# GpSimd's row transfers in five stages of a graph network: waiting for TensorE's products two groups ahead, in place of waiting for their own landings

## The edit

The waits for landings inside the batches go. In their place each transfer of a stage calls `passed(c)`, which lets GpSimd wait, at the first column of each group, until TensorE's semaphore of that stage stands at the group's number less LEAD = 2. The signal and the group differ by stage: `d_freed` and 14 columns in tables, front's `xh2_done` and 4 lookups in front (the lookups of `got_d` count on from those of `got_s`, so 392 lookups run beside 98 groups of nodes), `xh1_done` and 4 in own_projection, gat1's `xh2_done` and 4 in gat1, `freed` and 3 in high_digit. The waits for the store in tables, and each stage's last wait for all landings, stay.

```diff
-def gather_static(nc, table, index, out, arrived, columns=range(T), landed=None, batch=BATCH):
-
-    for i, c in enumerate(columns):
-        if landed is not None and i and i % batch == 0:
-            nc.gpsimd.wait_ge(arrived, 16 * (landed + i))
+def gather_static(nc, table, index, out, arrived, columns=range(T), passed=None):
+
+    for c in columns:
+        if passed is not None:
+            passed(c)
         nc.gpsimd.indirect_dma_start(out=out[:, c, :], out_offset=None, in_=table,
...
+LEAD = 2
+
+
+def beside(pool, signal, each, last):
+
+    def passed(c):
+        m = c // each - LEAD
+        if c % each == 0 and 0 < m <= last:
+            pool.wait_ge(signal, m)
+    return passed
...
-            if u == U // 2:
-                pool.wait_ge(arrived[k % 2], 16 * (U * (k // 2) + u))
+            passed(c)
...
-                fetch(pool)
+                fetch(pool, beside(pool, d_freed, U, NB - 1))
...
-        def look_up(pool):
-            gather_static(nc, net.TAB, src_u, got_s, looked_s, landed=0, batch=U)
-            gather_static(nc, net.TAB, dst_u, got_d, looked_d, landed=0, batch=U)
+        def look_up(pool, turned):
+            each = S
+            gather_static(nc, net.TAB, src_u, got_s, looked_s, passed=beside(pool, turned, each, NG))
+            later = beside(pool, turned, each, NODE_GROUPS)
+            gather_static(nc, net.TAB, dst_u, got_d, looked_d, passed=lambda c: later(T + c))
...
-                gather_static(nc, net.T1, src_u, Y, rows1_in, landed=0)
+                gather_static(nc, net.T1, src_u, Y, rows1_in, passed=beside(pool, projected, S, NG))
...
-                scatter_static(nc, net.J1, place, packed, moved, landed=0)
+                scatter_static(nc, net.J1, place, packed, moved, passed=beside(pool, projected, S, NG))
...
-                gather_static(nc, net.T2, q_u, Y, rows2_in, landed=0)
+                gather_static(nc, net.T2, q_u, Y, rows2_in, passed=beside(pool, counted, HU // 2, T // HU))
```

More of the change, by code:

```diff
@@ L465, in _, with scatter_static, fetch_target_rows @@
                 nc.tensor.matmul(ps[:, 0:1], net.earlier[:, :], r[:, 0:1, 0], start=True, stop=True).then_inc(r_carried, 1)
-BATCH = 8
-def gather_static(nc, table, index, out, arrived, columns=range(T), landed=None, batch=BATCH):
-    for i, c in enumerate(columns):
-        if landed is not None and i and i % batch == 0:
-            nc.gpsimd.wait_ge(arrived, 16 * (landed + i))
+def gather_static(nc, table, index, out, arrived, columns=range(T), passed=None):
+    for c in columns:
+        if passed is not None:
+            passed(c)
         nc.gpsimd.indirect_dma_start(out=out[:, c, :], out_offset=None, in_=table,
                                      in_offset=bass.IndirectOffsetOnAxis(ap=index[:, c:c + 1], axis=0)).then_inc(arrived, 16)
[L480 to L484, removed]
+def scatter_static(nc, table, index, rows, done, columns=range(T), passed=None):
+    for c in columns:
+        if passed is not None:
+            passed(c)
         nc.gpsimd.indirect_dma_start(out=table, out_offset=bass.IndirectOffsetOnAxis(ap=index[:, c:c + 1], axis=0),
                                      in_=rows[:, c, :], in_offset=None, bounds_check=EP - 1, oob_is_err=False).then_inc(done, 16)
-def fetch_target_rows(nc, net, pool, table, index, ring, arrived, stored):
+LEAD = 2
[5 more added lines that the diff above has]
+    return passed
+def fetch_target_rows(nc, net, pool, table, index, ring, arrived, stored, passed):
     rows = net.XD.rearrange("(p t) d -> p t d", t=T)
@@ L699, in _ @@
             def _(pool):
-                on_pool(pool)
+                on_pool(pool, freed)
             @block.vector
@@ L1125, in _ @@
                 def _(pool):
-                    on_pool(pool)
+                    on_pool(pool, xh2_done)
             @block.sync
@@ L1671, in phase_edges_and_attention @@
             phase_tables(nc, net, packed, place, src_u, dst_u,
-                         lambda pool: fetch_target_rows(nc, net, pool, inp["x"], dst_u, xd_ring, xd_arrived, xd_stored))
-        def look_up(pool):
-            gather_static(nc, net.TAB, src_u, got_s, looked_s, landed=0, batch=U)
-            gather_static(nc, net.TAB, dst_u, got_d, looked_d, landed=0, batch=U)
+                         lambda pool, passed: fetch_target_rows(nc, net, pool, inp["x"], dst_u, xd_ring, xd_arrived, xd_stored, passed))
+        def look_up(pool, turned):
[3 more added lines that the diff above has]
+            gather_static(nc, net.TAB, dst_u, got_d, looked_d, passed=lambda c: later(T + c))
             pool.wait_ge(looked_s, 16 * T)
@@ L1686, in phase_edges_and_attention, with fetch_sources, move_and_turn_back @@
             Y = sb("gat1_rows", [P, T, WA])
-            def fetch_sources(pool):
-                gather_static(nc, net.T1, src_u, Y, rows1_in, landed=0)
+            def fetch_sources(pool, projected):
+                gather_static(nc, net.T1, src_u, Y, rows1_in, passed=beside(pool, projected, S, NG))
                 pool.wait_ge(rows1_in, 16 * T)
             phase_own_projection(nc, net, fetch_sources)
-            def move_and_turn_back(pool):
-                scatter_static(nc, net.J1, place, packed, moved, landed=0)
+            def move_and_turn_back(pool, projected):
+                scatter_static(nc, net.J1, place, packed, moved, passed=beside(pool, projected, S, NG))
                 pool.wait_ge(moved, 16 * T)
@@ L1701, in phase_edges_and_attention, with fetch_rows @@
             Y = sb("gat2_rows", [P, T, WA])
-            def fetch_rows(pool):
-                gather_static(nc, net.T2, q_u, Y, rows2_in, landed=0)
+            def fetch_rows(pool, counted):
+                gather_static(nc, net.T2, q_u, Y, rows2_in, passed=beside(pool, counted, HU // 2, T // HU))
                 pool.wait_ge(rows2_in, 16 * T)
@@ L1713, in move @@
                     pool.wait_ge(loaded2, 16)
-            phase_attend_rows(nc, net, 1, Y, lambda pool: None, move)
+            phase_attend_rows(nc, net, 1, Y, lambda pool, projected: None, move)
         phase_segments(nc, net, packed, got_s, got_d)
@@ L1815, in _ @@
             def _(pool):
-                fetch(pool)
+                fetch(pool, c.sem["xh1_done"][0])
             @block.sync
@@ L1908, in _ @@
                 nc.gpsimd.tensor_copy(at[:, :], net.first_end[:, :]).then_inc(copied, 1)
-                on_pool(pool)
+                on_pool(pool, xh2_done if first_layer else None)
                 for m in range(NG):
```

## The program it belongs to

```python
edge_index = jnp.stack([src, dst])
h = jnp.maximum(_layernorm(x, axis=-1), 0.0)
x = x + _L0_gnn_ref(h, edge_index, edge_attr_16, W1, ..., W2, ...)   # two gat_conv
...
def gat_conv(x, src, dst, edge_attr, W, att_src, att_dst, W_edge, att_edge, bias):
    ...
    xh = (x @ W).reshape(N, H, C)
    alpha = leaky_relu(a_src[src_f] + a_dst[dst_f] + a_edge, NEG_SLOPE)
    ...
    out = jax.ops.segment_sum(xh[src_f] * alpha[..., None], dst_f, num_segments=N)
    return out.reshape(N, H * C) + bias
```

## Where the time went without the edit

| | us |
|---|---|
| median of 3 runs (6315.4 to 6319.56) | 6319.4 |
| the profiled execution, its own time | 6320.36 |
| its span | 6318.5 |
| GpSimd busy | 3713.9 (59% of the span) |
| VectorE busy | 4195.7 (66%) |
| TensorE busy | 3490.4 (55%) |
| ScalarE busy | 2932.1 (46%) |

### Its profile

The page is one execution under the profiler, slowest core; times in us unless marked ns, Lnnn a source line. Parts: engine busy times, 40 slices in busy tenths (PEclk is TensorE's granted clock), DMA queues, the critical chain, the costliest instruction groups (busy, mean ns, idle before and its releaser), DMA issues. The chain is left out here.

```text
span 6318.5 us, 75199 instructions
## 1 busy us (share of the span) xinstructions
PE 3490.4 (55%) x17463; PEld 2423.7 (38%) x17463; DVE 4195.7 (66%) x16010; ACT 2932.1 (46%) x7129; POOL 3713.9 (59%) x3700
## 2 busy tenths in 40 slices
PE   0525774625430000577777766888699984444443
PEld 0423553625420000344444434656466653343222
DVE  7359996519563697799999987777366654454332
ACT  1945775312200122566667656777466662232110
POOL 0655666656656467653544436666576617676777
PEclk9868998766665555798899988999899995656666
DMA  2224664535412366333544435555244437665333
GB/s 66 77 86 148 200 202 128 172 93 145 116 35 45 93 175 168 105 112 95 111 109 101 108 85 188 187 190 178 86 133 136 133 105 239 190 197 159 121 120 102
DMA packets 512369, 827.34 MB, mean 131 GB/s; under 512 B 108999, under 2 KB 193843, under 8 KB 510796
## 3 DMA queue, kind: packets, MB, share of 16 engines
q1 hardware_dynamic: 396011, 629.55, 30.7%
q0 software_dynamic: 115936, 193.21, 13.6%
HBM read 382.25 MB, written 452.03 MB: 132 GB/s over the span
## 5 line engine op out<-in xcount | busy, mean ns | idle before, releaser
L3038 POOL DMA_INDIRECT gcn_ring<-GT,gcn_index x588 | 587.4, 999 | 199.1 <-issue 170.8
L3139 DVE SCALAR_TENSOR_TENSOR gcn_acc<-gcn_acc,cont,gcn_ring 128x128 f32<-128x128 f32 x588 | 204.5, 348 | 563.9 <-DMA gcn_ring<-GT,gcn_index 562.9
L1575 POOL DMA_INDIRECT light_ring<-C,light_s_u x392 | 383.5, 978 | 327.7 <-DVE light_acc L1618 219.9
L485 POOL DMA_INDIRECT J<-packed,sort_place x392 | 421.8, 1076 | 186.2 <-issue 114.3
L3221 PE MATMUL gcn_psA<-ident,gcn_h 128*128 128x128 f32 x588 | 155.7, 416 | 598.2 <-DVE gcn_h L3142 597.7
L3188 ACT ACTIVATE gcn_hT<-gcn_psA 128x512 f32<-128x512 f32 x147 | 87.8, 597 | 696.8 <-PE gcn_psA L3221 696.4
L3221 PEld LDWEIGHTS gcn_psA<-ident,gcn_h 128*128 128x128 f32 x588 | 100.3, 208 | 636.5 <-DVE gcn_h L3142 636.5
L1418 ACT ACTIVATE tail_h<-tail_x,tail_nmr,tail_std 128x128 f32<-128x128 f32 x784 | 320.7, 483 | 8.6 <-DVE tail_nmr L1349 8.6
L2292 POOL DMA_INDIRECT out<-source_x,source_own_u x196 | 193.7, 988 | 211.9 <-DVE source_x L2378 160.6
L1469 PE MATMUL tail_psT<-ident,tail_h 128*128 128x128 f32 x784 | 144.0, 314 | 266.5 <-ACT tail_h L1418 266.5
L476 POOL DMA_INDIRECT got_s<-TAB,src_u x196 | 207.0, 1056 | 140.3 <-issue 59.5
(11 more groups left out here) (635 smaller groups left out, 13216.4 us busy)
## 6 DMA issues: line engine op xcount, KB each, us to landing
T<-front_t SPq DMA_DIRECT2D x196, 272.0 KB, 2.1
C<-light_acc SPq DMA_DIRECT2D x147, 256.0 KB
source_c<-C SPq DMA_DIRECT2D x147, 256.0 KB
GT<-source_r SPq DMA_DIRECT2D x147, 256.0 KB, 2.3
gcn_own<-GT SPq DMA_DIRECT2D x147, 256.0 KB
RC<-gcn_own SPq DMA_DIRECT2D x147, 256.0 KB
RG<-gat_rows SPq DMA_DIRECT2D x98, 264.0 KB
front_x<-in_x SPq DMA_DIRECT2D x98, 256.0 KB
```

Source lines behind the costliest of these rows:

```text
L485: nc.gpsimd.indirect_dma_start(out=table, out_offset=bass.IndirectOffsetOnAxis(ap=index[:, c:c + 1], axis=0), in_=rows[:, c, :], in_offset ...
L1575: nc.gpsimd.indirect_dma_start(out=ring[:, n % RING, j, :], out_offset=None, in_=tables[h], in_offset=bass.IndirectOffsetOnAxis(ap=index[: ...
L3038: nc.gpsimd.indirect_dma_start(out=ring[:, n % RING, j, :], out_offset=None, in_=net.GT[i], in_offset=bass.IndirectOffsetOnAxis(ap=index[: ...
L3139: nc.vector.scalar_tensor_tensor(out=acc[:, n % 2, j, :], in0=before, scalar=net.cont[:, c:c + 1], in1=ring[:, n % RING, j, :], op0=ALU.mu ...
```

## A guess before measuring

GpSimd's waits for its own landings were taken to set the end of four stages, VectorE that of tables. Terms 58.7 + 44.7 + 31.7 + 35.4 = 170.5 us off 6320.4 gave 6149.9, predicted 6149; own range 6132 to 6170, 8-in-10 range 6132 to 6200.

## Timing with the edit

Change in run time: -2.7%.

The changed kernel takes 6144.93 us in the median of 4 runs (6140.91 to 6149.61), beside 6317.4 us for the kernel before (6310.98 to 6319.56, 4 runs): a ratio of 0.9729, with a 95% interval of 0.9712 to 0.9746. The profiled execution took 6145.34 us, with a span of 6143.5.

What follows compares the result with a forecast made beforehand.

Steps and rivals of the forecast that it cites:

- Front: In front, 26 landing waits go and SP becomes the last at the barrier; gain 58.7 us.
- The reserve: In front, GpSimd through at about 1059, SP at the barrier at 1060.2: about 1 us in hand.
- The 37 moved lookups: In front, 37 lookups now run beside VectorE at 1.049 us instead of 0.94, costing 3.9 us.
- own_projection: In own_projection, 24 landing waits go, 45.8 us; the first new wait costs 1.1 us; gain 44.7 us.
- gat1: In gat1, 64.7 us of landing waits go, 33.0 us of standing still before the 13th scatter comes; gain 31.7 us.
- high_digit: In high_digit, 37.5 us of landing waits go, no new wait holds, moved gathers cost 2.1 us; gain 35.4 us.
- tables: In tables, VectorE's picking sets the end and GpSimd is 33 us ahead; gain 0.
- Front stays GpSimd's: Rival, chance 0.14: in front each lookup costs 0.1 us more, front ends 39 us later than forecast; 6187 us.
- Back-pressure: Rival, chance 0.07: unlanded transfers pile up where DMA engines are busy; only quiet stretches gain, 26 us; 6293 us.
- The waits are not what holds GpSimd: Rival, chance 0.02: the waits' time goes on to something unseen; 6319 us.
- Slower than before: Rival, chance 0.03: lookups take VectorE's time in front; at 2 us more per group, 6345 us.

Runs made afterwards that it cites:

- front_landing: The changed kernel, but front's lookups wait for their own landings again, 14 at a time; 6210.95 us, ratio to before 0.9827.
- lead0: The changed kernel with LEAD = 0 in place of 2, so GpSimd is paced by TensorE without a lead; 6182.19 us, ratio to before 0.978.
- free: The changed kernel with LEAD = T: no waits for TensorE or own landings in the five stages except each stage's last; 6120.44 us, ratio to before 0.9685.
- Gat1_landing: The changed kernel, but gat1's scatters wait for their own landings again, 8 at a time, not for TensorE; 6182.49 us, ratio to before 0.9791.
- three_landing: The changed kernel, but tables, own_projection and high_digit wait for their landings again (14, 8 and 8 at a time); 6238.7 us, ratio to before 0.9878.
- got_d_later: The changed kernel, but the 196 lookups of got_d and their copy stand behind own_projection's gathers; 6404.71 us in one run.
- batch_before: The changed kernel without TensorE waits; own_projection, gat1 and high_digit wait, per batch of 8, for the last but one batch's landing; 6115.56 us, ratio to before 0.9687.

## Looking back

### Why the prediction was right

**Front.** Forecast 58.7, measured 59.0. SP became the last, as forecast, and the lookups' means (1039 and 1044 ns) stayed under the 1.05 us that I allowed. The reserve was mis-sized: I expected GpSimd through at 1059, 1 us ahead of SP, and it was 4.5 us ahead. The 37 moved lookups stand in the sum at 3.9 us, and `got_d`'s 196 did take 4.0 us more (204.6 for 200.6). The step at fault leaves `got_s`'s 196 as they were; without the waits they took 3.3 us less (203.7 for 207.0); what makes them quicker isn't shown. With the waits back, front_landing has both totals of before again. The groups before, and then in front_landing:

```profile
L476 POOL DMA_INDIRECT got_s<-TAB,src_u x196 | 207.0, 1056 | 140.3 <-issue 59.5 <-POOLq L1668 41.4 <-DMA got_s<-TAB,src_u 39.4
L476 POOL DMA_INDIRECT got_d<-TAB,dst_u x196 | 200.6, 1024 | 92.8 <-issue 59.7 <-DMA got_d<-TAB,dst_u 33.1
```

```profile
L473 POOL DMA_INDIRECT got_s<-TAB,src_u x196 | 207.0, 1056 | 163.6 <-POOLq L1684 65.9 <-issue 59.3 <-DMA got_s<-TAB,src_u 38.5
...
L473 POOL DMA_INDIRECT got_d<-TAB,dst_u x196 | 200.9, 1025 | 93.3 <-issue 59.6 <-DMA got_d<-TAB,dst_u 33.7
```

SP sets the stage's end, so this miss doesn't show in the gain. The reserve hid more than half of lead0's wait.

**own_projection.** Forecast 44.7, measured 44.2. The new waits took 2.8 us where I had 1.1, and SP's wait is 56.5 for the 56 forecast.

**gat1.** Forecast 31.7, measured 29.5. The waiting came out as worked out: idle time before the scatters fell from 71.9 + 56.5 = 128.4 to 97.0, by 31.4, with one wait of 33.5 for the 33.0 forecast. The term that I left at nothing is the scatters' own time: 213.5 us in total before, 215.3 now, 219.2 in free. Cut where VectorE's work in the stage ends but for the mended row (1673, 1569 and 1571 us), the scatters beside VectorE and then those behind it read, before, now and in free:

```profile
L485 POOL DMA_INDIRECT J<-packed,sort_place x133 | 152.1, 1144 | 96.4 <-DMA J<-packed,sort_place 56.6 <-issue 39.8
L485 POOL DMA_INDIRECT J<-packed,sort_place x63 | 61.4, 974 | 32.0 <-issue 16.7 <-DMA J<-packed,sort_place 15.3
```

```profile
L482 POOL DMA_INDIRECT J<-packed,sort_place x147 | 167.6, 1140 | 82.1 <-issue 48.3 <-PE gat_psS L2237 33.8
L482 POOL DMA_INDIRECT J<-packed,sort_place x49 | 47.6, 972 | 14.9 <-issue 14.9
```

```profile
L482 POOL DMA_INDIRECT J<-packed,sort_place x171 | 194.9, 1140 | 55.9 <-issue 55.9
L482 POOL DMA_INDIRECT J<-packed,sort_place x25 | 24.3, 973 | 7.6 <-issue 7.6
```

A scatter takes 1.14 us beside VectorE (TensorE and ScalarE work there too) and 0.97 behind it in all three. What grows is the number beside it, from 133 to 147 and 171: 14 x 0.17 = 2.4 us and 38 x 0.17 = 6.5, for the 1.8 and 5.7 measured. The prediction counts such moved transfers in front and in high_digit, and not in gat1. Gat1_landing shows a spread of some 5 us in this term. SP's wait was 79.3, not 74, as SP's last store came earlier in the stage (337.2 - 79.3 = 258 us from its start; 366.7 - 105.4 = 261 before).

**high_digit.** Forecast 35.4, measured 36.0; the new waits cost 0.9 us in all, and the gathers themselves took 1.5 us more (200.4 for 198.9), where I had 2.1.

**tables.** Forecast 0; three_landing shows why, with 26.0 us of waits behind VectorE.

**The rivals.** *Front stays GpSimd's* fell with SP's wait at front's barrier. *Back-pressure* would have shown in longer transfers: own_projection's gathers take 950 ns on average with no landing waited for, and 947 in three_landing. *The waits are not what holds GpSimd* fell with the three kernels that put them back. *Slower than before* wanted front's groups to grow; got_d_later shows that even with no lookup beside it the second half keeps its pace. The figures of the Trainium skill's page "SBUF — State Buffer", section "A bandwidth-pool intuition that's wrong (but worth ruling out)", that I weighed, 620 ns alone and 3100 ns beside a `tensor_copy` of VectorE, don't show their size here: lookups of 1.04 us on average run in front, where VectorE is busy 0.91 of the time. None of VectorE's instructions there is a `tensor_copy`, so front does not test the figures as they are given.

**The sum.** The five stages were to give 170.5 us and gave 168.7. The median is 4.1 us under the forecast of 6149. In the profiled executions the excess is in the unchanged stages, 5.4 us shorter together (rest 7.4, gat2 -2.0), and 0.9 before front. The other kernels' rest, which no edit touches, spreads over 3757.9 to 3763.4, so I hang no cause on it. How close the total came is partly luck: gat2 was of its short kind in the profiles of both kernels, and the prediction knew of no other. One of the longer kind, 13 us, would have outweighed every term's miss.

### What to carry to other kernels

When an engine issues many small transfers and waits now and then for them to land, look at which landing it asks for: asking for the newest stopped it here for 1.9 to 3.0 us each time (24 times in a stage), asking one batch back cost 1.2 us in three stages together. Pacing by another engine's products was free while that engine was ahead, and cost the whole of its start-up where it began late (33.5 us in gat1). Before pacing, test without: here both free and batch_before, at ratios of 0.9685 and 0.9687, beat the changed kernel's 0.9729; the interval of batch_before (to 0.9713) just touches the changed kernel's (from 0.9712), and gat1 decides, with 307.4 and 306.6 us for 337.2. Count the transfers that come to run beside another engine, where each cost 0.17 us more in gat1. And follow a gain only as far as the next engine at the barrier: tables gave nothing, and front could give 59 us and no more, because SP was next.

### What the runs showed that I had not expected

Gat2, whose instructions are the same in every kernel, took 461.3 to 463.3 us in the profiles of five kernels (before among them) and 476.1 to 476.4 in those of four. The difference is VectorE's. In the changed kernel and in free, one operation's group reads:

```profile
L2073 DVE SCALAR_TENSOR_TENSOR gat_rows<-gat_rows,cont 128x132 f32<-128x132 f32 x195 | 97.7, 501 | 7.0
```

```profile
L2073 DVE SCALAR_TENSOR_TENSOR gat_rows<-gat_rows,cont 128x132 f32<-128x132 f32 x195 | 113.0, 580 | 7.0
```

195 instructions of one shape take 501 ns each on average in the one and 580 in the other, 15.3 us in all. The averages hide two kinds, of some 0.36 and 1.36 us. Once in each of its 49 groups GpSimd adds one tile to another (L1925, 1.26 us). In the changed kernel one such addition, with the instruction of VectorE that starts beside it, and one that starts beside no such instruction:

```profile
2184.89 1.26 POOL L1925 TENSOR_TENSOR gat_rows<-gat_rows,gat_own 128x512 f32<-128x512 f32 x1 [1.23 <-ACT gat_own L2197]
2184.93 1.37 DVE L2073 SCALAR_TENSOR_TENSOR gat_rows<-gat_rows,cont 128x132 f32<-128x132 f32 x1
...
2203.83 1.28 POOL L1925 TENSOR_TENSOR gat_rows<-gat_rows,gat_max 128x512 f32<-128x512 f32 x1
2206.04 1.53 DVE L2073 SCALAR_TENSOR_TENSOR gat_rows<-gat_rows,cont 128x132 f32<-128x132 f32 x4
```

In all nine traces the 1.36 us instructions are just those that start within 0.05 us of an addition's start, and they end 0.15 us behind its end; no 0.36 us one overlaps an addition by more than 0.02 us. So VectorE stands still until GpSimd's addition is done. Not every instruction of VectorE does: of the 196 of L2103 (BATCH_NORM_STATS2) in the changed kernel 62 overlap an addition, and their median is 276 ns like that of the others. 28 of the 49 additions meet such an instruction in the five traces, 43 in the four, and 15 times 1.0 us is the difference. In the changed kernel and in free alike the first 28 groups meet, and the next two do not; in free 15 more do then. What makes the groups fall back into step stays open: it goes with no edit, since free and batch_before, which both wait for next to nothing in the changed stages, lie on different sides, and no run here varies it. Since such a difference, at 13 to 15 us, can fall on any run, I compared stages and not only medians.

GpSimd's drain at the end of a block costs it 6.83 us after front's lookups and after own_projection's gathers, before the change and after, and 2.60 at the end of tables; it is on the path where GpSimd comes last, as in own_projection.
